# Setup tiles in the order of the later tiles, weight work in pieces, and a ternary weight made in the query stage

## The diff under test

The setup tiles 1 to 3 get the order of the later tiles: on TensorE the first transposes and a value projection stand ahead of the first key features, and one copy of the transposed input moves from VectorE to ScalarE. The weight work is cut into pieces of 512 columns and placed between the steps of the tile. VectorE makes two regions of the first feed-forward weight ternary; ScalarE makes the other two, and all of the second, by rounding (a scale and an added constant) and a sign. The second weight is loaded later, partly into other places and one region of it twice; it is summed in the last setup tile and the first query tile, its total is formed by GpSimd, and it is made ternary in query tiles 1 and 2 of the first row. The diff is cut to its core:

```diff
+        LATE = ((0, region[0], 0), (3, region[3], 0),
+                (2, S[:, 0:RG], 1), (0, region[1], 1), (3, region[0], 1), (1, region[1], 1))
...
+            def load_proj(k, i, dst):
+
+                sp.dma_start(dst.rearrange("p (j n) -> p j n", j=4), w_proj[4 * i * P:4 * (i + 1) * P, :]
+                             .rearrange("(j p) n -> p j n", p=P)).then_inc(ld_proj[k], 16)
 
             load_x(1)
             load_fc(0)
             load_fc(1)
             load_x(2)
             load_fc(2)
+            load_x(3)
             load_fc(3)
-            load_x(3)
-            load_proj(0)
-            load_proj(1)
-            load_proj(2)
             load_x(4)
-            load_proj(3)
+            sp.wait_ge(v_tern, 1)
+            load_proj(0, 0, region[1])
+            sp.wait_ge(v_tern, 2)
+            load_proj(1, 1, region[2])
+            sp.wait_ge(a_tern, 1)
+            load_proj(2, 3, region[0])
+            sp.wait_ge(ln_lo, 20)
+            load_proj(3, 2, S[:, 0:RG])
+            sp.wait_ge(f_full, 40)
+            sp.wait_ge(a_gpart, 2 * NJ)
+            load_proj(4, 0, region[1])
+            sp.wait_ge(a_tern, 4)
+            load_proj(5, 1, region[1])
...
                     project_T(u, off, D, (0,))
                     kv_sums(t - 1, u - 8, SUB - 1)
-                    project_T(u, off, D, (1,))
-                    if t == 2:
-                        weight_mean(0)
-                    project_T(u, off, D, (2, 3))
-                if t == 3:
-                    weight_mean(1)
...
+                if t == 3:
+                    pe.wait_ge(v_thr, 1)
                 square_sums(4 * t, t)
...
+                transpose_x(t + 1, 0)
                 project_v(u, off, 2)
-                if t == 0:
-                    pe.wait_ge(v_rf, 1)
-                for s in range(SUB):
-                    if t == 0 and s == 2:
-                        gather_max(2, (4, 5, 6))
-                    if t == 0 and s == 3:
-                        spread_max(2, W_Q, W_LN + 1)
-                    k_features(f, s)
-                    if s == 0:
-                        project_v(u, off, 3)
-                        if t == 3:
-                            project_T(PI[0], 0, 0, (0,))
-                    transpose_x(t + 1, s)
-                    if t == 3 and s < SUB - 1:
-                        project_T(PI[0], 0, 0, (s + 1,))
-                    if s:
-                        kv_sums(t, u, s - 1)
+                k_features(f, 0)
+                if t == 2:
+                    pe.wait_ge(v_ssb, t + 1)
+                    weight_mean(0)
+                project_v(u, off, 3)
+                query(0)
+                k_features(f, 1)
+                transpose_x(t + 1, 1)
+                query(1)
+                kv_sums(t, u, 0)
+                k_features(f, 2)
+                transpose_x(t + 1, 2)
+                query(2)
+                kv_sums(t, u, 1)
+                k_features(f, 3)
+                transpose_x(t + 1, 3)
+                query(3)
+                kv_sums(t, u, 2)
                 if t == 3:
                     kv_sums(t, u, SUB - 1)
...
+            def weight_sum(q, i, k, src):
+
+                j = 4 * i + k
+                A(ternary[q][:, j * D:(j + 1) * D], src[:, k * D:(k + 1) * D], ACT.Abs,
+                  accum_out=gpart[:, q, j:j + 1]).then_inc(a_gpart, 1)
...
+            def round_piece(p):
+
+                part, dst, q = LATE[p // 4]
+                act.wait_ge(v_ig, q + 1)
+                if q and p % 4 == 0:
+                    act.wait_ge(ld_proj[(3, 4, 2, 5)[p // 4 - 2]], 16)
+                if q == 0:
+                    act.wait_ge(ld[part], 32)
+                w = dst[:, p % 4 * D:(p % 4 + 1) * D]
+                A(w, w, ACT.Identity, scale=col(S_IG), bias=col(S_UP)).then_inc(a_rnd, 1)
+
+            def sign_piece(p):
+
+                part, src, q = LATE[p // 4]
+                act.wait_ge(a_rnd, p + 1)
+                act.wait_ge(a_gpart, NJ * (q + 1))
+                c0 = part * RG + p % 4 * D
+                ins = A(ternary[q][:, c0:c0 + D], src[:, p % 4 * D:(p % 4 + 1) * D], ACT.Sign, bias=col(S_DN))
+                if p % 4 == 3:
+                    ins.then_inc(a_tern, 1)
+
+            def late_ternary(first, last, *steps):
+
+                for p in steps:
+                    if p > first:
+                        sign_piece(p - 1)
+                    if p < last:
+                        round_piece(p)
...
+            def fc_sign(i, *pieces):
 
                 c = ORDER[i]
-                act.wait_ge(v_thr, q + 1)
-                act.wait_ge(a_gpart, NJ * (q + 1))
-                A(ternary[q][:, c * RG:(c + 1) * RG], region[c], ACT.Sign, bias=thr[:, q:q + 1]).then_inc(a_sign, 1)
+                act.wait_ge(v_thr, 1)
+                act.wait_ge(a_gpart, NJ)
+                for k in pieces:
+                    c0 = c * RG + k * D
+                    ins = A(ternary[0][:, c0:c0 + D], region[c][:, k * D:(k + 1) * D], ACT.Sign, bias=thr[:, 0:1])
+                    if k == 3:
+                        ins.then_inc(a_sign, 1)
...
+                sums(1, 1, region[2], 0, 1)
                 high(0)
+                sums(1, 1, region[2], 2, 3)
                 high(1)
+                sums(2, 3, region[0], 0)
                 exps(0)
+                sums(2, 3, region[0], 1, 2)
                 high(2)
+                sums(2, 3, region[0], 3)
                 exps(1)
                 denominators(q4, 0)
+                sums(3, 2, S[:, 0:RG], 0, 1)
                 high(3)
                 exps(2)
                 attention_high(q4, 0, 0)
+                sums(3, 2, S[:, 0:RG], 2, 3)
...
+                def weights(step):
+                    if b == 0 and t < TB - 1:
+                        p = 8 * t + step
+                        late_ternary(8, 24, p)
+                        if p == 23:
+                            late_ternary(8, 24, 24)
 
                 exp_q(q4, f, 0)
                 exp_q(q4, f, 1)
@@ -983,12 +1085,16 @@
                     exp_q(q4 + d, f, 2 * d + 1)
                     denominators(q4 + d - 1, d - 1)
                     high(d)
+                    weights(2 * d - 2)
                     if t == 1 and d == 1:
                         attention_high(q4 - 1, 0, 3)
                     attention_high(q4 + d - 1, t, d - 1)
+                    weights(2 * d - 1)
                 denominators(q4 + 3, 3)
+                weights(6)
                 if t < TB - 1:
                     attention_high(q4 + 3, t, 3)
+                weights(7)
...
+                def pieces(place):
+                    if t == 1:
+                        if place == 0:
+                            act.wait_ge(v_scale, 3)
+                            high_rows(0, S_WQ, 0, 1)
+                        if place == 1:
+                            high_rows(0, S_WQ, 2, 3)
+                        if place == 2:
+                            high_rows(3, S_O, 0)
+                        if place == 4:
+                            high_rows(3, S_O, 1, 2)
+                        if place == 5:
+                            high_rows(3, S_O, 3)
+                        if place == 6:
+                            fc_sums(1, 0)
+                        if place == 7:
+                            fc_sums(1, 1)
+                        if place == 8:
+                            fc_sums(1, 2, 3)
+                        if place == 9:
+                            fc_sums(2, 0, 1)
+                    if t == 2:
+                        if place < 2:
+                            fc_sums(2, 2 + place)
+                        if place == 4:
+                            fc_sums(3, 0, 1)
+                        if place == 5:
+                            fc_sums(3, 2, 3)
+                        if place == 8:
+                            fc_sign(0, 0)
+                        if place == 9:
+                            fc_sign(0, 1, 2, 3)
+                    if t == 3:
+                        if place < 4:
+                            fc_sign(1, place)
+                        if place in (4, 5):
+                            late_ternary(0, 8, place - 4)
+                        if place == 6:
+                            proj_sums(0, 0, region[1], 0, 1)
+                            late_ternary(0, 8, 2)
+                        if place == 7:
+                            proj_sums(0, 0, region[1], 2, 3)
+                            late_ternary(0, 8, 3)
+                        if place == 8:
+                            late_ternary(0, 8, 4)
+                        if place == 9:
+                            late_ternary(0, 8, 5, 6)
+                        if place == 10:
+                            late_ternary(0, 8, 7, 8)
+
                 for g in range(KD):
                     split_high(u, 4 * t, g, f)
-                    if t == 0 and g == 1:
-                        act.wait_ge(v_scale, 2)
```

(438 more changed lines are left out.)

22 lines of the change are left out of this document (11 added, 11 removed).

## What the kernel has to compute

```python
def reference(x, w_qkv, w_out, b_out, rf, W_fc, ln_w, ln_b, W_proj):   # x: 4 x 2048 x 512 f32
    xn = layernorm(x)
    q, k, v = heads(xn @ w_qkv.T)                      # 16 heads of 32
    fm = lambda z: exp(z @ rf.T / 8 - norm(z))         # 64 features
    q, k = fm(q), fm(k)
    kv = einsum('bhnf,bhnd->bhfd', k, v)               # over all 2048 tokens of a row
    s = (q @ kv) / (einsum('bhnf,bhf->bhn', q, k.sum(2)) + 1e-6)
    s = merge(s) @ w_out.T + b_out
    def ternary(W):                                    # W_fc: 2048 x 512, W_proj: 512 x 2048
        Ws = W / (mean(abs(W)) + 1e-6)                 # the mean of the whole weight is needed first
        return sign(Ws) * minimum(round(abs(Ws)), 1)
    h = layernorm(gelu(xn @ ternary(W_fc).T), ln_w, ln_b)
    return x + s * silu(h @ ternary(W_proj).T)
```

## The kernel as it stood

| quantity | value |
|---|---|
| median of 3 runs | 2022.27 us (2021.3 to 2027.63) |
| profiled execution, its own time | 2022.4 us |
| span of the profile | 2020.6 us |
| PE (TensorE) busy | 1958.6 us, 97% |
| DVE (VectorE) busy | 1527.6 us, 76% |
| ACT (ScalarE) busy | 1056.7 us, 52% |
| POOL (GpSimd) busy | 435.8 us, 22% |

### Profiler output for the unedited kernel

One profiled execution on the slowest core, in us unless ns is written; L12 is line 12 of the kernel. 1 busy time (PEld: TensorE's weight loads), 2 busy tenths in 40 slices (PEclk: granted clock), 3 DMA queues, 4 the chain that ended last, 5 costly groups with the idle time before them and its releaser, 6 DMA issues. The chain is left out here.

```text
span 2020.6 us, 40062 instructions
## 1 busy us (share of the span) xinstructions
PE 1958.6 (97%) x13765; PEld 917.5 (45%) x13765; DVE 1527.6 (76%) x2777; ACT 1056.7 (52%) x1779; POOL 435.8 (22%) x422
## 2 busy tenths in 40 slices
PE   6979999999999999999999999999999999999997
PEld 3544334444455433444455534444445653344443
DVE  6877775688977676588887687568888768657889
ACT  5675434555555443455555553455555544345554
POOL 3342000022344100012244310002225330000221
PEclk9999999999999999999999999999999999999998
DMA  5220000011111000001111000001101100000112
GB/s 185 85 105 1 1 1 11 11 52 42 42 55 41 1 1 11 0 21 62 37 38 58 27 1 1 12 0 63 35 33 59 48 7 1 1 11 11 34 39 73
DMA packets 33404, 66.58 MB, mean 33 GB/s; under 512 B 3190, under 2 KB 3324, under 8 KB 32764
## 3 DMA queue, kind: packets, MB, share of 16 engines
q1 hardware_dynamic: 33276, 64.89, 9.6%
HBM read 48.10 MB, written 16.78 MB: 32 GB/s over the span
## 5 line engine op out<-in xcount | busy, mean ns | idle before, releaser
L855 ACT ACTIVATE arena<-bank 128x512 f32<-128x512 f32 (+1 forms) x600 | 345.7, 594 | 314.0 <-PE bank L407 289.0
L407 PE MATMUL bank<-wpj,arena 128*128 (+1 forms) x2048 | 485.0, 379 | 3.0 <-ACT xat L855 1.5
L407 PE MATMUL bank<-xT,wfc 128*128 (+1 forms) x2048 | 482.0, 379 | 0.0
L407 PE MATMUL bank<-xT,wqkv 128*128 128x512 f16 (+1 forms) x1536 | 353.4, 383 | 5.0 <-DVE arena L1505 2.5
L855 ACT ACTIVATE arena<-arena,wn 128x512 f16<-128x512 f32 x256 | 184.8, 722 | 291.2 <-PE bank L407 288.3
L407 PEld LDWEIGHTS bank<-wpj,arena 128*128 128x128 f16 x2048 | 195.5, 98 | 254.1 <-ACT xat L855 18.4
L407 PEld LDWEIGHTS bank<-xT,wfc 128*128 (+1 forms) x2048 | 198.9, 98 | 241.9 <-issue 4.0
L1694 DVE SCALAR_TENSOR_TENSOR arena<-arena,wn 128x512 f16<-128x512 f32 x255 | 207.5, 814 | 133.8 <-ACT arena L855 128.6
L407 PEld LDWEIGHTS bank<-xT,wqkv 128*128 128x128 f16 x1536 | 144.8, 98 | 198.2 <-issue 28.0
L1703 DVE TENSOR_TENSOR arena<-arena 128x512 f32<-128x512 f32 x239 | 212.4, 889 | 0.0
L1240 POOL TENSOR_TENSOR xat<-xat,S (+1 forms) x60 | 88.4, 1473 | 438.8 <-DVE xat L1748 438.8
(11 more groups left out here) (189 smaller groups left out, 2199.5 us busy)
## 6 DMA issues: line engine op xcount, KB each, us to landing
S<-in_L_attn_x SPq DMA_DIRECT2D x17, 1024.0 KB, 5.4
out<-xat SPq DMA_DIRECT2D x64, 256.0 KB, 2.0
kvb<-in_L_attn_x SPq DMA_DIRECT2D x62, 256.0 KB, 2.6
S<-in_L_attn_w_qkv SPq DMA_DIRECT2D x3, 1024.0 KB, 7.4
S<-in_L_ffn_W_fc SPq DMA_DIRECT2D x3, 1024.0 KB, 4.8
S<-in_L_ffn_W_proj SPq DMA_DIRECT2D x3, 1024.0 KB, 5.3
xat<-in_L_attn_w_out SPq DMA_DIRECT2D x1, 1024.0 KB, 11.8
xat<-in_L_ffn_W_fc SPq DMA_DIRECT2D x1, 1024.0 KB, 4.7
```

The source lines that it names most:

```text
L407: return nc.tensor.matmul(o, lhsT, rhs, start=start, stop=stop, skip_group_check=True, **kw)
L855: return nc.scalar.activation(o, i, f, **kw)
```

## A guess before measuring

The matrix engine was taken to bound the kernel almost everywhere, so gains lie only in its setup waits. A 16 us gain less a 4 us query-stage charge gave 12 us faster: 2010 us, range 2002 to 2019.

## Timing with the edit

Run time stayed within half a per cent, down by 0.22%.

The changed kernel took 2020.18 us (median of 20 runs, 2018.93 to 2023.33) against 2024.65 us before (20 runs, 2021.3 to 2028.24). The ratio is 0.9978, with a 95% interval of 0.9973 to 0.9984: 4.5 us faster, where 12 had been forecast. The two profiled executions differ by 2.8 us in span (2020.6 and 2017.8 us); single runs of the kernel before lie up to 7 us apart, and its profiled one is among the faster.

The account below looks back on a forecast made before the run.

Parts of the forecast that it names:

- The setup's gain: Setup tiles 1 to 3: new order and smaller pieces win 16 us of the 22.2 us excess.
- 22 us excess: Setup tiles 1, 2 and 3 run 5.3, 6.8 and 10.1 us too long, 22.2 us, the ceiling of the gain.
- 6 us of the excess: Setup tiles: 6 us left unrecovered, as VectorE gets more work in tile 1 and tile 3 keeps ternary work.
- The reason given: Setup tile 3: it keeps two regions of ternary work, so the gain doesn't reach the 22.2 us ceiling.
- The price of the query stage: First query stage: 4 us charged for ScalarE's added pieces in both tiles and VectorE's wait on GpSimd's total.
- By sum they did fit: Query tile: 16 pieces raise ScalarE from 14.8 to about 25 us of 29.0, fitting by sum but in fixed order.
- the 0.62 us it took from the sums: First query stage: each of ScalarE's 12 sums and 32 rounding and sign pieces takes 0.62 us, about 27 us.
- the mis-sized term: First query stage: VectorE's wait on GpSimd's total, given no size of its own within the 4 us charge.
- The strongest way to a slower kernel: First query stage: nearly all 27 us delay the exponentials, about 2033 us; chance of slower by over 0.3%: 0.08.

## Review

### Why the prediction was right about the setup and wrong about the query stage

**The setup's gain: right.** The prediction said that the new order and the small pieces win 16 us of a 22 us excess in the setup tiles. The trace shows the setup ending 15.4 us earlier, and with the reduction and 28 pieces taken out the kernel took 2007.42 us against 2024.04 before, 16.6 us less. That 6 us of the excess would stay was a judgement without a sum behind it. What stays is mostly in tile 3, as supposed: it takes 48.2 us where a tile of that kind without weight work takes 42.4. The reason given, VectorE's two regions of ternary work, isn't what its longest wait shows: TensorE's 3.7 us there end on ScalarE's exponentials, these waited 2.8 us for VectorE, and VectorE had waited 4.0 us for ScalarE, which did four weight pieces directly before its part, from 159.4 to 162.2 us. That is a reading of the trace; taking those pieces away was not tried.

**The price of the query stage: wrong, and this decided the outcome.** The prediction charged 4 us for 44 weight pieces on ScalarE and for VectorE's wait on GpSimd's total together. The stage gave back 12.7 us: from the norm transposes of query tile 1 to the first output projection TensorE takes 32.32 us where it took 23.89, and from there to an output projection of query tile 3 it takes 50.37 where it took 46.08. Of the lead of 15.4 us that leaves 2.7, as the two profiled executions differ (2.8); the medians differ by 4.5.

The main cause is GpSimd's reduction of one column across the partitions. Replacing it alone by one multiplication, with every wait kept, brought the kernel from 2020.18 to 2012.28 us: 7.9 us. The prediction looked at who needs the total. It overlooked what stands behind the reduction in GpSimd's own order. The reduction held GpSimd for 17.3 us, and the rounding of the next query tile's squares stood behind it: it started at 210.24 us, and at 203.37 with the reduction replaced. VectorE waited 7.1 us for it with the attention's numerators behind that, and TensorE lost 5.7 us and another 2.5 us at a lowered clock. Before the change the total was spread by a TensorE matmul against ones, which took 0.35 us:

```profile
149.24 0.35 PE L407 MATMUL bank<-gsum,ones 128*128 128x1 f32 x2 [3.91 <-DVE gsum L1432]
```

The 3.91 us ahead of it, a wait for the sum in the last setup tile, are among the waits that the change set out to save.

The second part is the weight pieces on ScalarE. With the 28 pieces alone taken out the kernel took 2015.54 us, 4.6 us less. By sum they did fit, as the prediction said (ScalarE is busy 23.7 of the 36.1 us of query tile 2), though they were dearer than the 0.62 us it took from the sums: 0.81 us a rounding and 0.72 us a sign. By the trace they cost time by place: a sign and a rounding stand ahead of the read that frees the denominators' bank, and the end of each of the two query tiles is 1.8 us longer, 3.6 of the 4.6 us. That 4 us comes near the price of these pieces alone is luck as much as judgement, for no sum led to it. It left nothing for the reduction, and that is the mis-sized term: it measured 7.9 us with the pieces in place and 8.1 without them.

**The strongest way to a slower kernel didn't come.** It had nearly all of the pieces' time, 27 us, delaying the exponentials. The pieces came to 34.5 us of work on ScalarE (13.0 for the roundings, 11.5 for the signs, 10.0 for the 12 sums), but taking out 28 of the roundings and signs gave back only 4.6 to 4.9 us. The sums were not taken out; the stretch of TensorE that holds them takes 27.0 us (169.85 to 196.87) where it took 26.0 (186.06 to 212.01).

The Trainium skill, "GPSIMD Engine Reference", section 2.1 (Instruction dispatch), says that the first call of a freshly loaded GpSimd kernel pays about 6 us more, with no instruction visible in the profile. The trace agrees that time passes without a record, though more than 6 us of it (0.40 us of 17.3 is shown). With one more reduction early in the setup the later one still held GpSimd for 17.7 us, so here an earlier use saved nothing. Section 4.1 (Engine selection) of the same page names GpSimd for a reduction along the partitions; for a single column the rows here point the other way, 0.35 us on TensorE against 17.3 us on GpSimd, and they decide.

### What to carry to other kernels

A rare instruction on an idle engine isn't free even where the reader of its result shows no wait: look at what stands behind it in that engine's order, and measure its hold by the start of the next instruction, where that one was ready, and not by its own record. When work moves to an engine with room, ask which release of a buffer now stands behind each piece: a sign and a rounding, 1.3 us ahead of one PSUM read, made two query tiles 1.8 us longer each. Compare the stretches of the bounding engine stage by stage: a small net change here was 15.4 us won and 12.7 us lost.

### What the runs showed of the hardware that was not expected

- A reduction across the partitions of a 128x1 column held GpSimd for 15.2 to 17.7 us each time, with a record of 0.40 us that starts 3.4 to 7.6 us into the hold. With two of them in one kernel the first held it for 15.2 us and the second for 17.7.
- After TensorE had been idle for 5.73 us, the granted clock in the next 7.1 us was 0.63, part of it at the lower level of 1.2 GHz, and the gap of 5.73 us cost 8.3 us in all.
